# An adaLN block with gated linear attention and top-2 experts: gate rows through memory, earlier table loads, and a last block and batch in halves

## The diff under test

The gate rows no longer go through eight products with a picking matrix into PSUM and four VectorE copies. SyncE writes them to memory and reads them back to all partitions, ahead of the loads of the expert weights. ScalarE's setup copies come after the first normalization. TensorE runs 12 small products on the identity first. Each table load of ScalarE stands ahead of the wait it stood behind. The last expert block is computed into two PSUM banks, signalled, scaled and scattered by halves, with a holding product before each half; the last batch is fetched, combined and stored in two halves, and the stores of batches 5 and 6 stand ahead of it.

```diff
+WARM = (12, 0)
...
+        bWarm = psD
...
+        def final(j):
+
+            return isinstance(j, int) and j == NBLK - 1
...
+            sp.wait_ge(s["rows_fin"], 1)
+            sp.dma_start(gate_dram.rearrange("o (b n) -> (o b) n", b=B), Wmod[0:B, 0:2 * D]).then_inc(s["gate_row"], 16)
+            sp.wait_ge(s["gate_row"], 16)
+            sp.dma_start(Gate[:].rearrange("p b j d -> p (b j d)"), gate_dram.to_broadcast([P, B * 2 * D])).then_inc(s["gate"], 16)
             sp.dma_start(W1[:, :, 1, :].bitcast(F32), w1T).then_inc(s["w1_in"], 16)
...
-            for b in range(2, B - 3):
+            for b in range(2, B - 1):
                 store(b)
             results(NBLK)
-            fetch(B - 1)
-            for b in range(B - 3, B):
-                store(b)
-            sp.wait_ge(s["out_dma"], 16 * B)
+            yh = y_dram.rearrange("(b p k h c) d -> p b k h (c d)", p=P, b=B, k=TOP, h=2)
+            for h in range(2):
+                sp.dma_start(Y[:, B - 1, :, 2 * h:2 * h + 2, :].rearrange("p k c d -> p k (c d)"), yh[:, B - 1, :, h, :]).then_inc(s[f"y_in{B - 1 + h}"], 16)
+            for h in range(2):
+                sp.wait_ge(s["yfin"], B + h)
+                sp.dma_start(ov[:, B - 1, 2 * h:2 * h + 2, :], X[:, B - 1, 2 * h:2 * h + 2, :]).then_inc(s["out_dma"], 16)
+            sp.wait_ge(s["out_dma"], 16 * (B + 1))
...
             def c(j, r, turn):
 
                 wait(pool, "held", j + B - 1 if isinstance(j, int) and j < HELD else j + B)
-                wait(pool, "ys", j * BH + BH)
-                carry_wait()
                 to = slot_of(j, r)
+                if not final(j):
+                    wait(pool, "ys", j * BH + BH)
+                    carry_wait()
                 for half in range(BH):
+                    if final(j):
+                        wait(pool, "held", j + B + half)
+                        wait(pool, "ys", j * BH + half + 1)
+                        carry_wait()
...
             def root(b, k, mv, lnv, out):
+                table(LOG)
 
                 if b == 0:
                     act.wait_ge(s["const"], 1)
                 wait(act, mv, C * b + C)
-                table(LOG)
...
             def r1(b, u):
                 root(b, 0, "mv1", "lnv1", "rstd1")
-                if b == 0:
-                    setup()
...
                 ins.then_inc(s["xhat1"], 1)
+                if b == 0:
+                    setup()
...
             def ht(b, u):
+                if b == 0:
+                    act.wait_ge(s["cols"], 4)
...
             def sex(b, u):
+                table(LOG)
                 wait(act, "sh", b + 1)
                 wait(act, "w01", b)
-                table(LOG)
...
             def b(j, r, turn):
                 for n in range(HB):
                     k = slice(n * KB, (n + 1) * KB)
+                    table(GELU)
                     wait(act, "h_ps", j * HB + (n + 1))
-                    table(GELU)
...
             def c(j, r, turn):
-                wait(act, "y_ps", j + 1)
+                if final(j):
+                    wait(act, "y_half", 1)
+                else:
+                    wait(act, "y_ps", j + 1)
...
                 for half in range(BH):
+                    if final(j) and half:
+                        wait(act, "y_ps", j + 1)
+                    y = bank_y(j, r + final(j) * half)[:, 0:BT].rearrange("p (h d) -> p h d", h=BH)
...
-            def spread():
-
-                for i in range(4):
-                    dve.wait_ge(s["gate_ps"], i + 1)
-                    v.tensor_copy(Gate[:, :, 2 * i:2 * i + 2, :],
-                                  bGate[i][:].rearrange("p (b j d) -> p j b d", b=2, j=2)).then_inc(s["gate"], 1)
...
             def scan(b, u):
-                if b == 0:
-                    spread()
...
             def wob(b, u):
                 wait(dve, "wo_fin", 1)
-                wait(dve, "gate", 4)
+                wait(dve, "gate", 16)
...
-            def combine(b):
+            def combine(b, c=slice(0, C), part=0):
...
-            for b in range(5, B):
+            for b in range(5, B - 1):
                 combine(b)
+            for h in range(2):
+                combine(B - 1, slice(2 * h, 2 * h + 2), h)
...
+            def warm(n):
+
+                for i in range(n):
+                    mm(bWarm[:, 0:P], Id, Id, start=True, stop=True)
+
+            pe.wait_ge(s["ident"], 1)
+            warm(WARM[0])
             pe.wait_ge(s["wmod_in"], 16)
...
-            def gate_rows():
-
-                pe.wait_ge(s["rows_all"], 1)
-                pe.wait_ge(s["pick_all"], 1)
-                pe.wait_ge(s["rows_fin"], 1)
-                for b in range(B):
-                    ins = mm(bGate[b // 2][:, b % 2 * 2 * D:(b % 2 + 1) * 2 * D], PickAll[:, b, :], Wmod[0:B, 0:2 * D], start=True, stop=True)
-                    if b % 2:
-                        ins.then_inc(s["gate_ps"], 1)
...
             def gl(b, u):
                 wait(pe, "pt", C * b - 3)
+                if b == 0:
+                    pe.wait_ge(s["cols"], 4)
+                    pe.wait_ge(s["rows_all"], 1)
+                    pe.wait_ge(s["wgl"], 1)
                 wait(pe, "hT", b + 1)
                 mm(bGl[:], Wgl[:], HT[:], start=True, stop=True).then_inc(s["gl_ps"], 1)
-                if b == 0:
-                    gate_rows()
```

More of the change, by code:

```diff
@@ L58, in build_program @@
     y_dram = nc.dram_tensor("expert_out", (TOP * N, D), F32, kind="Internal").ap()
+    gate_dram = nc.dram_tensor("gate_rows", (1, B * 2 * D), F32, kind="Internal").ap()
     with ExitStack() as ctx:
@@ L81, in build_program @@
         PadAt = sb("PadAt", [P, E], I32)
-        Gate = sb("Gate", [P, 2, B, D])
+        Gate = sb("Gate", [P, B, 2, D])
         XR = [sb(f"XR{r}", [P, BH, RW]) for r in range(RING)]
@@ L178, in build_program @@
         YS += [QB[:].rearrange("p h t -> p (h t)").rearrange("p (r h d) -> p r h d", h=BH, d=D)[:, r] for r in range(EB - TURN)]
-        PickAll = O[0:B].rearrange("b c v -> b (c v)").rearrange("b (k p) -> b k p", k=B)
         a_ctx.close()
@@ L195, in build_program @@
         bSetup, bRows, bWgl = psT, psS0, pjB
-        bGate = [psS0, pjB, psS1, psD]
+        bWarm = psD
         CNT = C * E
@@ L222, in build_program @@
         names = ("c_in wmod_in gl_in proj_in attn_in w1_in w2_in xin0 xin1 xin2 ident_a ident const hmask count0 "
-                 "silu_act silu_dve cols_ps cols rows_all_ps rows_all rows_ab rows_mul rows_fin pick_all gate_ps gate "
+                 "silu_act silu_dve cols_ps cols rows_all_ps rows_all rows_ab rows_mul rows_fin gate_row gate "
                  "wgl_ps wgl neg_b wo_fin bn1 mv1 lnv1 rstd1 nmr xhat1 xT1 hT gl_ps relu gl_sb ex1 ln1 cum dif fd "
@@ L228, in build_program @@
                  "w_lo steps table0 cnt_ps cnt_sb table tab_row tab_e pad_at padrow pads "
-                 "xt_ps xt_hi xt_lo w1_b h_ps gelu y_ps ys ids xblk0 xblk1 xblk2 xblk3 "
+                 "y_half xt_ps xt_hi xt_lo w1_b h_ps gelu y_ps ys ids xblk0 xblk1 xblk2 xblk3 "
                  "ysc0 ysc1 ysc2 ysc3 ysc4 ysc5 ysc6 ysc7 ysc8 ysum ygb yfin out_dma ").split()
-        names += [f"y_in{b}" for b in range(B)]
+        names += [f"y_in{b}" for b in range(B + 1)]
         s = {n: sem(n) for n in names}
@@ L596, in sg @@
             def sg(b, u, c):
+                table(SILU)
                 wait(act, "vg_ps", C * b + c + 1)
                 wait(act, "o_sb", 2 * (b - 2) + c // 2 + 1)
-                table(SILU)
                 nc.scalar.activation(Sg[u][:, c, :], bV[c][:, DV:], ACT.Silu).then_inc(s["sg"], 1)
@@ L611, in sq @@
                 if b == 0:
-                    act.wait_ge(s["gate_ps"], 4)
+                    act.wait_ge(s["gate_row"], 16)
                 nc.scalar.activation(Sq[:, 2 * half:2 * half + 2, :], bO[half][:].rearrange("p (c v) -> p c v", c=2),
@@ L671, in c @@
                 to = slot_of(j, r)
-                y = bank_y(j, r)[:, 0:BT].rearrange("p (h d) -> p h d", h=BH)
                 for half in range(BH):
+                    if final(j) and half:
+                        wait(act, "y_ps", j + 1)
+                    y = bank_y(j, r + final(j) * half)[:, 0:BT].rearrange("p (h d) -> p h d", h=BH)
                     nc.scalar.activation(YS[to][:, half, :], y[:, half, :], ACT.Copy,
@@ L720, in setup @@
                 v.tensor_scalar(NegGb[:], Gb[:], -1.0, None, ALU.mult).then_inc(s["neg_b"], 1)
-                dve.wait_ge(s["ident"], 1)
-                v.tensor_copy(PickAll, IdRw[0:B, 0:B].rearrange("b (k o) -> b k o", o=1).to_broadcast([B, B, P])).then_inc(s["pick_all"], 1)
                 dve.wait_ge(s["rows_all"], 1)
@@ L899, in wob @@
                 wait(dve, "wo_fin", 1)
-                wait(dve, "gate", 4)
+                wait(dve, "gate", 16)
                 wait(dve, "at_ps", b)
-                v.tensor_tensor(WoB[:], Wo[:], Gate[:, 0, b, :].rearrange("p (o d) -> p o d", o=1).to_broadcast([P, 2, D]),
```

(30 more changed lines are left out.)

## The computation

```python
mod = (_silu(L0_c) @ L0_wmod).reshape(8, 6, 1, -1)
sa, ca, ga, sb, cb, gb = (mod[:, i] for i in range(6))
ga = (2 * (ga >= 0) - 1) * jnp.maximum(jnp.abs(ga), 0.25)
gb = (2 * (gb >= 0) - 1) * jnp.maximum(jnp.abs(gb), 0.25)
h = _layernorm(x) * (1 + ca) + sa
x = x + ga * attention(h)          # gated linear attention, 4 heads, then rms norm, silu gate, Wo
h = _layernorm(x) * (1 + cb) + sb
x = x + gb * experts(h)            # softmax over 8 experts, top 2, each x -> 512 (gelu) -> 128
```

## Where the time went without the edit

| what | value |
|---|---|
| median of 3 runs | 383.25 us |
| the profiled execution's own time | 381.84 us |
| span of its profile | 379.1 us |
| TensorE busy | 327.6 us (86%) |
| VectorE busy | 253.7 us (67%) |
| ScalarE busy | 246.6 us (65%) |
| GpSimd busy | 172.8 us (46%) |
| granted TensorE clock, mean | 0.971 |
| granted clock from 190 to 250 us | 0.91 |
| TensorE busy from 33 to 100 us | 62.33 of 67.00 us |
| TensorE busy from 190 to 250 us | 45.79 of 60.00 us |
| TensorE busy from 250 to 364 us | 113.22 of 114.00 us |
| TensorE busy from 364 to 379 us | 0.00 of 15.00 us |
| share of time the DMA engines were busy, 13 to 22 us | 0.92 |
| ScalarE's table loads | 22, 1283 ns each, 28.2 us |

### One profiled run, no edit

One profiled execution on the slowest core, in us unless ns is written; L12 is line 12 of the kernel. 1 busy time (PEld: TensorE's weight loads), 2 busy tenths in 40 slices (PEclk: granted clock), 3 DMA queues, 4 the chain that ended last, 5 costly groups with the idle time before them and its releaser, 6 DMA issues.

```text
span 379.1 us, 8457 instructions
## 1 busy us (share of the span) xinstructions
PE 327.6 (86%) x2302; PEld 282.6 (75%) x2303; DVE 253.7 (67%) x821; ACT 246.6 (65%) x563; POOL 172.8 (46%) x212
## 2 busy tenths in 40 slices
PE   3798899898998989989796497889999999999930
PEld 2447678595785948859486497889999999999930
DVE  4366999999999979779875845376343334444962
ACT  3639598788987889787672276575655565556610
POOL 5000000450714417054170273457888887776770
PEclk9999999999999999999998789999999999999985
DMA  6880000010100101001012031123543322226734
GB/s 179 271 327 3 0 0 3 15 43 1 45 16 21 39 0 42 17 22 37 1 51 63 12 103 44 43 62 92 166 113 94 92 76 85 79 66 217 255 109 138
DMA packets 27414, 28.85 MB, mean 76 GB/s; under 512 B 4285, under 2 KB 22112, under 8 KB 27248
## 3 DMA queue, kind: packets, MB, share of 16 engines
q1 hardware_dynamic: 22832, 19.92, 17.7%
q0 software_dynamic: 4544, 8.47, 6.8%
HBM read 16.62 MB, written 12.67 MB: 77 GB/s over the span
## 4 chain that ended last, share of the span: by engine, by line
PE 58%; DVE 20%; issue 9%; ACT 5%; POOL 3%; DMA 3%; DVEq 1%; POOLq 0%; SPq 0%; ACTq 0%
PE ps L1346 15%; PE ps L1213 5%; PE ps L1332 5%; PE ps L1334 4%; PE ps L1333 4%; PE ps L1272 4%; POOL expert_out L465 3%; PE ps L1186 3%; DVE O L895 2%; PE ps L1263 2%; DVE Ms L890 2%; DVE PT L858 2%; PE ps L1248 2%; PE ps L1136 2%; PE ps L1222 2%
## 5 line engine op out<-in xcount | busy, mean ns | idle before, releaser
L454 POOL DMA_INDIRECT expert_rows<-HR,SlotI x64 | 71.5, 1117 | 21.2 <-issue 20.9
L465 POOL DMA_INDIRECT expert_out<-YS,Ids x62 | 67.3, 1085 | 19.8 <-issue 18.6
L1346 PE MATMUL ps<-W,G 128*128 x624 | 75.9, 275 | 0.0
L442 POOL TENSOR_TENSOR PadP<-IdRw 128x1 f32<-128x1 f32 x47 | 11.9, 253 | 139.9 <-DVE HR L942 126.3
L1346 PEld LDWEIGHTS ps<-W,G 128*128 128x128 f32 x624 | 73.1, 192 | 0.0
L1332 PE MATMUL ps<-XThi,W1b 128*128 128x256 f32 x156 | 48.0, 308 | 8.6 <-ACT G L657 4.9
L1056 DVE CAST W1b<-W 128x1024 fp32r x39 | 27.5, 704 | 35.1 <-PE ps L1334 28.1
L657 ACT ACTIVATE G<-ps 128x512 f32<-128x512 f32 x78 | 46.4, 598 | 6.2 <-PE ps L1334 0.6
L1333 PE MATMUL ps<-XTlo,W1b 128*128 128x256 f32 x156 | 44.5, 285 | 0.0
L1334 PE MATMUL ps<-XThi,W1b 128*128 128x256 f32 x156 | 44.5, 285 | 0.0
L674 ACT ACTIVATE YS<-ps,Ids 128x128 f32<-128x128 f32 x62 | 19.4, 365 | 34.8 <-PE ps L1346 33.6
(11 more groups left out here) (197 smaller groups left out, 650.1 us busy)
## 6 DMA issues: line engine op xcount, KB each, us to landing
XR<-expert_rows SPq DMA_DIRECT2D x39, 130.0 KB, 2.3
Y<-expert_out SPq DMA_DIRECT2D x8, 512.0 KB, 5.5
W<-in_w1T SPq DMA_DIRECT2D x1, 2048.0 KB, 8.5
W<-in_w2T SPq DMA_DIRECT2D x1, 2048.0 KB, 12.8
out<-X SPq DMA_DIRECT2D x8, 256.0 KB, 3.8
expert_rows<-PadRow SPq DMA_DIRECT2D x9, 130.0 KB
expert_rows<-HR,SlotI POOLq DMA_INDIRECT x64, 2.4
expert_out<-YS,Ids POOLq DMA_INDIRECT x62, 2.5
```

The lines of the kernel that those rows point to most:

```text
L454: nc.gpsimd.indirect_dma_start(rows_dram, bass.IndirectOffsetOnAxis(ap=SlotI[u][:, k, c:c + 1], axis=0), HR[u][:, k, c, :], None, bounds_c ...
L465: nc.gpsimd.indirect_dma_start(y_dram, bass.IndirectOffsetOnAxis(ap=Ids[to][:, half, 0:1], axis=0), YS[to][:, half, :], None, bounds_check ...
L1346: ins = mm(bank_y(j, r)[:, half * D:(half + 1) * D], G[r % 2][:, k, t], w2, start=(k == 0), stop=(k == KH - 1))
```

## Measured

Change in run time: -3.0%.

The changed kernel took 371.63 us, the median of 4 runs (369.89 to 374.82), against 383.11 us of the kernel before on the same chip (4 runs, 381.94 to 385.56): a ratio of 0.9702, with a 95% interval from 0.9613 to 0.9791. The profiled execution of the changed kernel took 369.89 us and its span is 367.0 us, 12.1 less than before. So both kinds of number are given where they differ.

The account below looks back on a forecast made before the run. It took TensorE to set the pace at the start and be mostly busy in the loop, and GpSimd to be behind at the end. Gains of 7.2 + 2 + 0.5 = 9.7 us led to 373.5 us, range 370.0 to 377.5.

Parts of the forecast that it names:

- the start: Before VectorE's first scan: gate rows through memory and ScalarE's setup copies moved later gain 7.2 us (22.89 - 15.7).
- the handover: Where attention hands over to the expert blocks: two ScalarE table loads ahead of their waits give about 2 us.
- the end: Last scatters, fetch and combining: halving the last batch and moving other stores, less added costs, give about 0.5 us.
- an input at 15.7 us: Start: VectorE's first scan has its input at about 15.7 us, with the first transposes 1.9 us earlier.
- Its next step: Loop behind the start, TensorE mostly busy: it shifts by as much as the scan gains, 7.2 us.
- inside the loop they bring nothing: Table loads of 1.28 us moved ahead of waits: little comes of it inside the loop, where ScalarE is mostly busy.
- GpSimd, not TensorE, is behind at the end: Last two blocks: GpSimd scatters long after TensorE is done, so signalling the last block by halves gives nothing.
- The second holding product: Last block's scatters on GpSimd: a second holding operation costs about 0.5 us (0.64 and its issue, less 0.30).
- The last batch in halves: Last fetch of 3.95 us and three combining steps of 0.69: halving them hides about 1.0 us.
- the other stores out of the way: Last batch: having the other stores out of the way gives about 0.3 us more.
- the second issue: Last batch: fetching in halves needs a second issue, which costs 0.34 us.
- The way to no gain that was named: Start: gate rows queue behind loads until 22 us, delaying the first output projection; about 2 us left, ending near 381.5 us.

## Review

### Why the prediction held, and where its terms were off

The prediction was 373.5 us with a range from 370.0 to 377.5; measured were 371.63 us against 383.11. Its sum was 9.7 us, made of 7.2 at the start, 2 at the handover and 0.5 at the end. The medians gave 11.48 and the traces 12.1: 8.19, 3.32 and 0.59 (1.01 less 0.42). All three terms had the right sign; the handover was clearly too small, the start by 1 us or not at all, and the end came out right partly by luck. Three marks are used below: the first product of the first expert block, that of the sixth block, called block 5 (blocks count from 0), and the issue of the last fetch of expert results.

**The main cause.** The gate rows no longer go through TensorE ahead of VectorE's first scan. With the gate rows put back there alone, and all else as changed, the kernel took 376.09 us (373.2 to 377.22), and its first expert product came at 215.26 us instead of 207.98. Without the added first products, the same step was 370.97 us against 376.42, with no overlap of the runs, and 209.32 us against 215.75. So this one thing is 6.4 to 7.3 us of the 12.1 in the traces, and 4.5 to 5.5 us of the 11.5 in the medians: about half of the gain. The traces say more than the medians in part because the granted clock fell once more, to 0.66 and 0.67 from 40 to 45 us, in both kernels with the gate rows back on TensorE, and read 1.00 there in the two without.

**Start, 7.2 forecast, 8.19 in the changed kernel's trace, 7.12 in another of the same work.** The reasoning was that 7.19 us of gate products and the copies behind them hold up the scan, whose input is ready long before, and that the input itself would come 1.9 us earlier by the new order of setup. It forecast an input at 15.7 us; it came at 14.48. The forecast was late because it took the durations of the setup products, transposes and first projection from the trace of before as they stood. All of them ran at half pace, 1.2 GHz. The 12 products added at the front raised the clock: the transposes took 0.66 us instead of 1.09, the first projection 1.10 instead of 2.07. With these products left out the scan started at 15.41 us, close to the forecast. The prediction did not speak of them at all. Its next step, that the loop shifts by as much as the scan, held only roughly: without them the scan was 7.48 us earlier than before and the first expert product 6.85 (216.17 - 209.32). With them it came at 207.98 us, and at 209.05 in the kernel that differs only in the last expert block, so behind the scan they gave 0.3 to 1.3 us, and the times show none of it (370.97 us without, 371.63 with).

**What the prediction did not see in the gate products.** It read 7.19 us as the price of 16 passes. In large part the price was the clock. With the gate rows back on TensorE and the 12 products out, the kernel took 376.42 us; with the picking matrix and the rows it picks from made 128 deep instead of 8, and zeros in the matrix, it took 372.72. That is 3.70 of the 5.45 us that the gate products cost in the medians of these kernels. The 16 passes fell from 7.19 to 4.90 us, the projections behind them ran at full pace, and the first expert product came 3.80 us earlier. The Trainium skill, "TensorE: Matmul & The Clock Gate", Part 1 on the HAM clock gate, says that the gate is set "based on how busy the PE has been recently". By that rule unbroken work raises the clock. The products 8 rows deep did not: in the kernel with them and the 12 first products the granted clock read 0.50 from 12 to 20 us while TensorE was busy for all 8 of them, and in all three traces with such products the two passes right behind them took 2.08 us. With 128 rows the trace agrees with the rule: the two passes took 1.02 us. Whether the rows in use count, or what stands in them, stays open.

**Handover, 2 forecast, 3.32 measured.** The mechanism was right and the count was wrong: this is the term that was mis-sized most. The prediction took two loads of 1.28 us on the path from one row of waits (4.4 us ahead of one load). There were three steps, 0.76, 1.28 and 1.28 us, at the first expert blocks and at blocks 4 and 5, where the order of ScalarE's work switches to the logarithm's table for the last batch and back to gelu's. The waits ahead of those loads for VectorE were in the trace of the kernel before and weren't counted (ScalarE's waits there, 30 to 250 us: total us, times, longest):

```profile
ACT L483 <- DVE MV L758: 3.5, 2, 3.2
...
ACT L483 <- DVE Sh L933: 1.7, 1, 1.7
```

With all table loads put back alone the kernel took 376.07 us and lost 3.42 us in this stretch. That inside the loop they bring nothing held: there the output projections of two batches are 23.46 us apart with the loads on either side of their waits. The Trainium skill, "ScalarE: Activation LUTs", What ACT_TABLE_LOAD costs, puts the load itself at about 1283 ns, which this trace has to the nanosecond. It adds about 1380 ns of drain for every switch, and there the trace differs: the load at 223.62 us is followed by the gelu at 224.91, 1.29 us later, and begins as the copy ahead of it ends.

**End, 0.5 forecast, 0.59 measured.** That GpSimd, not TensorE, is behind at the end held: ScalarE had scaled the first half of the last block at 351.5 us and GpSimd came to it at 354.6. The second holding product was put at 0.5 us and cost 0.09 (2.19 us instead of 2.10 with the block put back whole), because it took 0.22 us and not 0.64, and stood largely in the time of the issue that was there before. The last batch in halves was put at 1.0, the other stores out of the way at 0.3 and the second issue at 0.34 lost, 0.96 together; from fetch to end they gave 1.01. The first half landed after 2.96 us instead of 3.95 and its combining hides behind the second's landing; no run takes the three apart. The 0.42 us lost between block 5 and the last fetch are 0.11 at GpSimd's last three pairs of scatters and 0.31 ahead of them, nearly all in one step at about 250 us, where two blocks follow each other on TensorE after 3.79 us instead of 3.49; what it is stays open. In kernels with the same work there this stretch varies by 1.0 us from trace to trace (122.36 to 123.38). So the end's sum, 0.5 against 0.59, is partly luck: the holding product cost less than forecast, and a loss that nobody forecast stood in its place.

**The way to no gain that was named,** the gate rows' trip through memory queueing behind the loads and holding up the first output projection, did not happen. The gate rows came back from memory 4.7 us after their issue at 16.87 us, and their first reader, the scaled output weights, started at 28.19 us. The expert weights, queued behind them, were not waited for.

### What to carry to other kernels

Before pricing a TensorE stretch, compare the duration of equal shapes in it and elsewhere: a pass that takes twice as long as its twin is a clock, not work, and the change may cure it or keep it. A product that uses few rows of the array can be long and still leave the clock low, as here with 8 rows, so a small spread or broadcast by TensorE at the start can cost more than its passes; do it by DMA where nothing needs it soon, or make it deep. Before reading a difference of 1 us from two traces, look how far two traces of the same work differ. For table loads count every switch on the stretch where another engine sets the pace, not only the one with the longest wait ahead.

### What the runs showed of the hardware

- TensorE's clock did not rise in 7.19 us of unbroken products that were 8 rows deep, and rose within 4.90 us of the same products 128 rows deep. With the clock up from the added first products, one trace lost it in 1.02 us of idle ahead of the gate projection (granted clock 0.83 from 9.5 to 10.5 us, 0.50 from 12 to 20), and the changed kernel's and two more kept it over an equal gap.
- The granted clock of a window reads 1.00 from the start of the kernel before although the gate products took 7.19 us there, exactly as where it reads 0.50. At the start of a kernel the durations tell the pace and the column does not.
- The added first products did not pay in time: 370.97 us without them, 371.63 with them, though the changed kernel's trace is 1.34 us ahead at the first expert product, and another of the same work 0.27. After them TensorE idled for 3.33 us and fell to half pace again until about 23 us; in the kernel without them but with the 128-row gate products the gap in that place was 0.87 us, and the two passes that took 2.05 us took 1.10.
